# Normalising the feed's rows on ScalarE, with scale and shift as two whole-batch operations on VectorE

## What was changed

The feed computes a column shift = -mean * rstd for each batch. ScalarE then writes rstd * x + shift, a tile at a time. VectorE multiplies that by the scale row and adds the shift row, each in one operation over the whole batch. On VectorE the numerators and the gated Wo, and then the new column, stand in front of routing. On GpSimd the power stands behind three sends instead of four.

```diff
@@ GpSimd
-                        send(b - 1, 1 - s, 0)
+                        send(b - 1, 1 - s, 0, 0, T - 1)
                     if within(b + 1) and not (isinstance(b, int) and b == -1):
                         root(b + 1, 1 - s)
+                    if within(b - 1):
+                        send(b - 1, 1 - s, 0, T - 1, T)
@@ VectorE
+                def centre(b, s):
+                    dve.wait_ge(S["rstd"], b + 1)
+                    nc.vector.scalar_tensor_tensor(out=shift[:, s, :], in0=mv[:, s, :, 0], scalar=-1.0,
+                                                   in1=rstd[:, s, :], op0=ALU.mult, op1=ALU.mult
+                                                   ).then_inc(S["centred"], 1)
                 def modulate(b, s):
                     landed(dve, b, s, ahead.mod_in, ld2, 16)
-                    if later(b, 1):
-                        dve.wait_ge(S["h"], b * T)
-                    for t in range(T):
-                        nc.vector.scalar_tensor_tensor(out=xm[:, t, :], in0=X_all[:, b * T + t, :],
-                                                       scalar=mv[:, s, t, 0:1], in1=room(b, s, ahead.mod2, mod2[:, s, :, :])[:, 0, :],
-                                                       op0=ALU.subtract, op1=ALU.mult).then_inc(S["centred"], 1)
-                    dve.wait_ge(S["rstd"], b + 1)
-                    hold(dve, S["centred"], b * T + T)
+                    by = room(b, s, ahead.mod2, mod2[:, s, :, :])
+                    hold(dve, S["scaled"], b * T + T)
+                    nc.vector.tensor_tensor(xm[:, :, :], xm[:, :, :], by[:, 0, :].unsqueeze(1).to_broadcast([P, T, D]),
+                                            ALU.mult).then_inc(S["centred"], 1)
                     if later(b, 2):
-                        dve.wait_ge(S["rows"], (b - 1) * (2 * T))
-                    for t in range(T):
-                        nc.vector.scalar_tensor_tensor(out=h[:, s, t, :], in0=xm[:, t, :],
-                                                       scalar=rstd[:, s, t:t + 1], in1=room(b, s, ahead.mod2, mod2[:, s, :, :])[:, 1, :],
-                                                       op0=ALU.mult, op1=ALU.add).then_inc(S["h"], 1)
+                        hold(dve, S["rows"], (b - 1) * (2 * T))
+                    dve.wait_ge(S["centred"], b * 2 + 2)
+                    nc.vector.tensor_tensor(h[:, s, :, :], xm[:, :, :], by[:, 1, :].unsqueeze(1).to_broadcast([P, T, D]),
+                                            ALU.add).then_inc(S["h"], T)
...
                 def step(b, s):
+                    first = isinstance(b, int) and b < 0
                     if within(b + 1):
                         residual(b + 1, 1 - s)
+                    if within(b + 3) and not first:
+                        normalise(b + 3, 1 - s)
+                        gated_out(b + 3, 1 - s)
+                    if within(b + 1):
+                        centre(b + 1, 1 - s)
                     inverses(b, s)
                     if within(b):
                         route(b, s)
                     if within(b + 1):
                         modulate(b + 1, 1 - s)
-                    if within(b + 3):
+                    if first:
                         normalise(b + 3, 1 - s)
                         gated_out(b + 3, 1 - s)
@@ ScalarE
+                def normal(b, s):
+                    act.wait_ge(S["centred"], b * 2 + 1)
+                    if later(b, 1):
+                        act.wait_ge(S["h"], b * T)
+                    for t in range(T):
+                        nc.scalar.activation(xm[:, t, :], X_all[:, b * T + t, :], ACT.Identity,
+                                             bias=shift[:, s, t:t + 1], scale=rstd[:, s, t:t + 1]
+                                             ).then_inc(S["scaled"], 1)
                 def step(b, s):
+                    if within(b + 1):
+                        normal(b + 1, 1 - s)
                     if within(b):
                         scale(b, s)
```

More of the change, by code:

```diff
@@ L1067, in feed @@
         rstd = kit.sb("rstd", [P, 2, T])
+        shift = kit.sb("shift", [P, 2, T])
         xm = kit.sb("xm", [P, T, D])
@@ L1094, in feed @@
             "w_in2", "set_up", "wog_done", "ct", "ao_done", "x1",
-            "stats", "mv", "var", "rstd", "centred", "h", "tp", "hT", "logits", "exp", "own", "mask", "rank",
+            "stats", "mv", "var", "rstd", "centred", "scaled", "h", "tp", "hT", "logits", "exp", "own", "mask", "rank",
             "place", "weight", "rows", "consts",
@@ L1227, in root, with send @@
                     nc.gpsimd.tensor_tensor(rstd[:, s, :], var[:, s, :], half[:, :], ALU.pow).then_inc(S["rstd"], 1)
-                def send(b, s, c):
-                    if c == 0:
+                def send(b, s, c, first=0, last=T):
+                    if c == 0 and first == 0:
                         hold(pool, S["place"], b + 1)
-                    for t in range(T):
+                    for t in range(first, last):
                         hold(pool, S["rows"], b * (2 * T) + (c * T + t + 1))
@@ L1301, in residual @@
                     nc.vector.tensor_scalar(var[:, s, :], mv[:, s, :, 1], EPS, None, ALU.add).then_inc(S["var"], 1)
+                def centre(b, s):
[3 more added lines that the diff above has]
+                                                   ).then_inc(S["centred"], 1)
                 def modulate(b, s):
                     landed(dve, b, s, ahead.mod_in, ld2, 16)
-                    if later(b, 1):
-                        dve.wait_ge(S["h"], b * T)
-                    for t in range(T):
-                        nc.vector.scalar_tensor_tensor(out=xm[:, t, :], in0=X_all[:, b * T + t, :],
-                                                       scalar=mv[:, s, t, 0:1], in1=room(b, s, ahead.mod2, mod2[:, s, :, :])[:, 0, :],
-                                                       op0=ALU.subtract, op1=ALU.mult).then_inc(S["centred"], 1)
-                    dve.wait_ge(S["rstd"], b + 1)
-                    hold(dve, S["centred"], b * T + T)
-                    if later(b, 2):
-                        dve.wait_ge(S["rows"], (b - 1) * (2 * T))
-                    for t in range(T):
-                        nc.vector.scalar_tensor_tensor(out=h[:, s, t, :], in0=xm[:, t, :],
-                                                       scalar=rstd[:, s, t:t + 1], in1=room(b, s, ahead.mod2, mod2[:, s, :, :])[:, 1, :],
-                                                       op0=ALU.mult, op1=ALU.add).then_inc(S["h"], 1)
+                    by = room(b, s, ahead.mod2, mod2[:, s, :, :])
+                    hold(dve, S["scaled"], b * T + T)
+                    nc.vector.tensor_tensor(xm[:, :, :], xm[:, :, :], by[:, 0, :].unsqueeze(1).to_broadcast([P, T, D]),
+                                            ALU.mult).then_inc(S["centred"], 1)
+                    if later(b, 2):
+                        hold(dve, S["rows"], (b - 1) * (2 * T))
+                    dve.wait_ge(S["centred"], b * 2 + 2)
+                    nc.vector.tensor_tensor(h[:, s, :, :], xm[:, :, :], by[:, 1, :].unsqueeze(1).to_broadcast([P, T, D]),
+                                            ALU.add).then_inc(S["h"], T)
                 def route(b, s):
```

## What the kernel has to compute

```python
x = x + ga * attention(h)
h = _layernorm(x) * (1 + cb) + sb           # per batch: rows cb, sb of 256 values
scores = sigmoid(h @ gate_w.T)              # 8 experts
_, sel = top_k(scores + expert_bias, 2)
routed_in = h[token_ids] * scores_sorted    # rows sorted by expert
```

## Where the time went without the edit

| | us |
|---|---|
| median of 3 runs | 1507.51 |
| lowest and highest | 1504.81, 1507.83 |
| the profiled execution's own time | 1504.93 |
| span of its trace | 1503.2 |
| busy over the whole span: TensorE, VectorE, GpSimd, ScalarE | 1371.4, 1185.4, 963.5, 740.1 |
| busy from 1020 to 1050 us (in the feed): VectorE, TensorE, GpSimd, ScalarE | 26.40, 25.56, 23.20, 9.44 |

### One profiled run, no edit

How to read it: one execution, slowest core, us unless ns; L and a number is a source line. 1 busy time by engine, 2 the same in 40 slices (tenths; PEclk the granted TensorE clock), 3 DMA queues, 4 the chain that set the end, 5 groups by cost and what they waited for, 6 DMA issues and landing times. The chain is left out here.

```text
span 1503.2 us, 37654 instructions
## 1 busy us (share of the span) xinstructions
PE 1371.4 (91%) x9814; PEld 917.6 (61%) x9815; DVE 1185.4 (79%) x4205; ACT 740.1 (49%) x1720; POOL 963.5 (64%) x719
## 2 busy tenths in 40 slices
PE   7899989999999999999999997788781899979997
PEld 4556656666666666666666665566561565546665
DVE  4977769999999999999999996888884555415444
ACT  2344446566656565665656561333332577723322
POOL 2445568888888888888888883577776000077773
PEclk9999999999999999999999998767775899989999
DMA  5775573333433343333343356976743344445553
GB/s 174 260 234 170 169 213 86 104 91 105 119 102 93 98 118 99 96 93 103 91 107 94 106 159 167 250 250 216 232 156 118 116 144 142 134 153 157 167 174 101
DMA packets 165697, 216.47 MB, mean 144 GB/s; under 512 B 20192, under 2 KB 121488, under 8 KB 165648
## 3 DMA queue, kind: packets, MB, share of 16 engines
q1 hardware_dynamic: 122544, 167.65, 37.9%
q10 hardware_dynamic: 31920, 28.06, 5.6%
q0 software_dynamic: 11184, 20.20, 5.0%
HBM read 133.44 MB, written 85.29 MB: 146 GB/s over the span
## 5 line engine op out<-in xcount | busy, mean ns | idle before, releaser
L788 POOL TENSOR_SCALAR att_shifted<-att_scaled,att_top 128x512 f32<-128x512 f32 x256 | 533.9, 2090 | 119.9 <-DVE att_top L823 73.4
L954 ACT ACTIVATE att_prob<-att_t 128x512 f32<-128x512 f32 (+3 forms) x1024 | 401.4, 438 | 277.4 <-PE att_t L886 273.5
L823 DVE CUSTOM_DVE_ANT_0 att_scaled<-att_s,table 128x512 f32<-128x512 f32 (+3 forms) x1024 | 454.8, 484 | 18.7 <-PE att_s L870 17.8
L883 PE MATMUL att_t<-ident,att_shifted 128*128 128x128 f32 x2560 | 415.9, 276 | 3.1 <-POOL att_shifted L788 3.0
L883 PEld LDWEIGHTS att_t<-ident,att_shifted 128*128 128x128 f32 x2560 | 297.8, 141 | 42.3 <-ACT att_prob L954 24.9
L834 DVE TENSOR_SCALAR att_shifted<-att_scaled,att_top 128x128 f32<-128x128 f32 (+2 forms) x768 | 272.7, 487 | 0.0
L1790 POOL DMA_INDIRECT merge_routed<-done_d,slot x128 | 126.4, 988 | 197.7 <-issue 197.7
L870 PE MATMUL att_s<-K,Q 96*128 96x512 bf16 (+3 forms) x1024 | 246.9, 302 | 2.2 <-PEq L445 1.6
L886 PE MATMUL att_t<-att_future,att_identb 128*128 128x128 bf16 x1024 | 224.1, 219 | 0.0
L899 PE MATMUL att_o<-att_prob,att_V 128*32 128x512 f32 (+3 forms) x2048 | 190.3, 444 | 1.3 <-ACT att_ctxT L932 1.3
L1235 POOL DMA_INDIRECT region_d<-feed_rows,feed_place x128 | 142.2, 1111 | 61.7 <-issue 46.4
(11 more groups left out here) (166 smaller groups left out, 1778.9 us busy)
## 6 DMA issues: line engine op xcount, KB each, us to landing
ctx_d<-att_ctxT ACTq DMA_DIRECT2D x64, 256.0 KB, 2.0
q_d<-proj_part SPq DMA_DIRECT2D x32, 384.0 KB, 2.5
k_d<-proj_part SPq DMA_DIRECT2D x32, 384.0 KB, 2.8
Q<-q_d SPq DMA_DIRECT2D x64, 192.0 KB, 2.9
K<-k_d SPq DMA_DIRECT2D x64, 192.0 KB, 3.4
exp_rows<-region_d ACTq DMA_DIRECT2D x39, 256.0 KB, 2.8
done_d<-exp_y SPq DMA_DIRECT2D x39, 256.0 KB, 2.2
proj_x<-in_x SPq DMA_DIRECT2D x16, 512.0 KB, 5.0
```

Source lines behind the costliest of these rows:

```text
L788: nc.gpsimd.tensor_scalar(shifted[:, r, :], scaled[:, r, :], 0.0, top[:, r, 0:1], ALU.max, ALU.subtract).then_inc(pooled, 1)
L823: last = nc.vector.tensor_tensor_reduce(scaled[:, r, c:c + w], s_ps[r][:, c:c + w], table[:, g, h, N - w:N], 1.0, 0.0, ALU.mult, ALU.max, ...
L883: last = nc.tensor.matmul(t_ps[u % 2][:, c:c + P], shifted[:, u % SLOTS, c:c + P], ident[:, :], start=True, stop=c not in diagonal, is_tra ...
L954: nc.scalar.activation(out, src, ACT.Exp).then_inc(exped, 1)
```

## Measured

The edit cost 0.62% of the run time.

The changed kernel takes 1517.66 us (median of 17 runs, 1508.46 to 1521.1) against 1507.51 us before (17 runs too, 1502.9 to 1510.89): ratio 1.0062, 95% interval 1.005 to 1.0074. It is 0.6% slower.

What follows compares the result with a forecast made beforehand. VectorE, with GpSimd nearly as full, was taken to bound the feed at 13.1 us a batch. VectorE's 8 us saving was outweighed by GpSimd holds: about half of 22 us, 11 us more, giving 1518 us, range 1498 to 1531.

Steps and rivals of the forecast that it cites:

- upper bound of 22 us: In the feed: if all GpSimd holds count, a batch takes 14.7 us, 22 us more over 14 batches.
- VectorE's saving: On VectorE in the feed: scale and shift take about 2.9 us instead of 3.47, 8 us less over 14 batches.
- GpSimd held up by the new whole-batch operations: In the feed: two more long two-operand VectorE operations delay sends, up to 2 us a batch against 1.05 us idle.
- The power stands behind three sends and becomes a thing that VectorE waits for: In the feed: VectorE can't shift or route until GpSimd's power (1.04 us), behind three sends of about 1.26 us, is out.

## Review

### Why the prediction was right in its number and wrong in its reason

The main cause is VectorE's wait for late loads at the head of the feed, in one step above all. VectorE takes its work in the order written, and the change puts the product of attention's numerators and inverse sums in front of routing. In step 1, in which batch 1 is routed, the operands, those of batch 4, land at about 963 us, because the DMA engines are full from 930 to 960 us (busy share 0.96) with the feed's loads and 2.8 MB of expert weights (2 x 704, 2 x 512 and 384 KB by the DMA issues). VectorE waited 2.32 us there before, with routing and modulation done meanwhile, and waits 10.68 us now. The feed, from the place cast of the first batch to that of the last (the cast that writes where a batch's rows go), grew by 8.2 us, and 7.0 of them lie between the first two of these casts. Two results carry this. Moving that one product forward, in that one step of the kernel before, with nothing else changed, costs 11 us (1519.73 us, ratio 1.0073); in its trace the casts stand 12.4 us further apart, 6.8 of them at the wait, and the rest follows in later steps. And with the weights loaded late, so that the queue is free, the changed kernel takes 1510.6 us (1.0016) and the kernel before 1507.39 us (1.0003): the gap falls from 0.62% to about 0.13%. Putting only that step back in the changed kernel did not recover it (1515.32 us): the next step's product then waited 3.48 us for batch 5, and the rest was lost in small waits that were not isolated. Loading only batch 4's inverses earlier did not recover it either (1516.02 us): VectorE then waited 2.99 us for them and 6.26 us for the gate rows of the next operation. So it is the late loads together that the moved product meets.

The Trainium skill's page "Trainium Kernel Development and Optimization", section Key Constraints, says that DMAs issued from SyncE's, ScalarE's and GpSimd's queues run on the same 16 DMA engines and interleave. This case agrees: weights issued on GpSimd delayed a store on SyncE's queue, behind whose landing the load of batch 4's inverses stands: from its issue to the issue that waits for its landing, 9.8 us passed with them and 1.9 us without.

The prediction, step by step:

- **The time.** 1518 us was forecast, 1517.66 measured. The agreement is luck: the 11 us put down to GpSimd were half of an upper bound of 22 us, a half for which no row was given, and what was lost was lost elsewhere. So it confirms nothing about the reasons.
- **VectorE's saving, 0.6 us a batch, 8 us in all if it alone sets the pace.** The operations did shrink, by 0.99 us a step (3.47 to 2.48). Of that about 0.55 us goes to the new column with its wait (from the end of the gated Wo at 1017.96 to routing at 1018.51), and the ranks come late more often, because only modulation, and no longer the numerators too, lies between the mask that routing makes and the use of the ranks: 2.3 us of waits in five steps, against 0.2 before. The ten intervals between the place casts in the middle of the feed went from 135.11 to 134.08 us: 0.1 us a step. The saving was sized about right as work and hardly appeared as time.
- **GpSimd held up by the new whole-batch operations, up to 2 us a batch, 11 us expected.** This is the step that failed. In the middle steps nothing was lost. The 128 sends took 132.0 us instead of 142.2. The power was held (mostly 2.04 or 1.67 us instead of 1.04), a send beside the scale operation took 1.44 to 1.67 us instead of 0.96, and the send that had run under the numerators' product, 2.23 to 2.62 us, was no longer there: the product moved to where the power stands, so its hold was moved, not added. The prediction added the new holds and forgot to take the old one away. It also reckoned with up to 2 us for the two new operations, where a send lost 0.48 to 0.71 us. The trace shows the send that began at 1022.32 ending at 1023.76, inside the second operation (1023.04 to 1024.27) and 0.82 us after the end of the first, as the send of 2.62 us had ended 0.83 us after the gated Wo: a gap of 0.1 us between the two let it through. In place of this loss the runs showed the wait for the late loads, 7.0 of the 8.2 us.
- **The power stands behind three sends and becomes a thing that VectorE waits for.** Right, and small in the middle: 0.34 us a step, since the numerators' product covers it. At the tail, with no numerators left, it is exposed, 2.17 and 1.94 us, and the last four intervals between place casts grew from 45.87 to 48.11 us; but with the old operations and the old tail, and only the one product moved, they took 48.56 us, so this is not more than they vary. Bringing the power forward by one send cut the longest wait to 1.2 us; the time moved by less than the runs can show.
- **What it left out.** It counted 14 equal batches. Which operand the moved product would wait for, and where the loads are late, wasn't asked, though VectorE's wait of 2.32 us for the same load was there in the trace before the change.

On the hold itself, the Trainium skill's page "SBUF — State Buffer", section Who interferes with whom, says that a VectorE instruction with two inputs in SBUF contends with a GpSimd instruction that reads SBUF. The power agrees (1.04 us alone, up to 2.04 beside the numerators' product). The same section infers that such an instruction leaves the making of DMA descriptors on GpSimd alone; the indirect sends of this kernel, which read their places from SBUF, differ from that: 0.96 us alone, 1.44 to 2.62 us beside such operations. The measurement decides.

What stays open: why the changed kernel with the late step put back loses 2.4 us in its middle steps and more at the end, and whether the 2 us left with a free queue are all the tail's. TensorE's granted clock is open too. From 940 to 960 us its mean was 0.74 of full speed before and 0.59 after (0.5 is 1.2 GHz, 1 is 2.4 GHz), and 0.78 in the changed kernel with the weights late; in the 20 us ahead of that TensorE had been busy for 17.20, 14.51 and 14.51 us. The runs of the changed kernel below 1511 us had 0.938 or 0.939 over the span, those above 1517 us 0.931 to 0.934. TensorE's busy time over the span did not grow (1371.4 us before, 1370.4 after), but no run tells whether the lower clock costs some of the loss or only goes with the waiting.

### What to carry to other kernels

Before moving an operation forward on an engine that takes its work in order, find when its operands land in the worst step, not in the typical one: work that stood in front of it was hiding that delay. A wait of a few microseconds for a DMA in the trace of before is a warning, for all work that a new order puts behind that wait pays the whole delay. And when an operation that disturbs another engine is moved, take its old disturbance off the bill before adding the new one.

### What the runs showed of the hardware

A GpSimd operation held by VectorE gets through in a gap of 0.1 us between two operations: two products of 1.23 us each, 0.1 us apart, cost a send 0.48 to 0.71 us, and it ended 0.82 us after the first, inside the second, while the numerators' product and the gated Wo back to back (1.22 and 0.69 us) had cost it 1.27 to 1.66 us.

A small transfer waits long among full DMA engines: from the issue of a store of 96 KB to the issue that waits for its landing, 9.8 us passed where the DMA engines were busy for a share of 0.96 (930 to 960 us), and 1.9 us at 0.59. Loading one operand earlier in the same full stretch moved the wait to the next operand (6.26 us), and the time between the first two place casts hardly changed (21.33 instead of 22.67 us).
